# A block of global attention and six local layers: earlier casts, seven maximum units per head instead of eight, and the last two heads projected from sums kept on the chip

**Trace summary.** One profiled execution on the slowest core, in us unless ns is written; L12 is line 12 of the kernel. 1 busy time (PEld: TensorE's weight loads), 2 busy tenths in 40 slices (PEclk: granted clock), 3 DMA queues, 4 the chain that ended last, 5 costly groups with the idle time before them and its releaser, 6 DMA issues. The chain is left out here.

```text
span 751.4 us, 15957 instructions; the slowest of 8 cores (735.7 to 751.4 us)
## 1 busy us (share of the span) xinstructions
PE 630.1 (84%) x5711; PEld 357.0 (48%) x5711; DVE 547.7 (73%) x1072; ACT 444.3 (59%) x900; POOL 458.8 (61%) x350
## 2 busy tenths in 40 slices
PE   3806978989999989167999888999999999999985
PEld 2402322323333323024666556666667666666664
DVE  6617845856876861089888688888888998888872
ACT  4610534645655657125677666777777787777761
POOL 7561222247635400059878598887988988888750
PEclk9955989999999999669999999999999999999996
DMA  3443145323223200517332344363445436322320
GB/s 101 127 134 102 53 114 174 67 70 91 81 73 95 78 22 25 133 42 210 103 85 72 131 112 114 78 181 85 114 121 165 112 87 195 92 75 68 85 58 12
DMA packets 55912, 73.98 MB, mean 98 GB/s; under 512 B 11290, under 2 KB 37022, under 8 KB 55054
## 3 DMA queue, kind: packets, MB, share of 16 engines
q1 hardware_dynamic: 55834, 72.96, 34.9%
HBM read 54.86 MB, written 18.07 MB: 97 GB/s over the span
## 5 line engine op out<-in xcount | busy, mean ns | idle before, releaser
L1728 DVE TENSOR_REDUCE maxima<-max_ps 128x1 f32<-128x1024 f32 (+1 forms) x128 | 154.7, 1224 | 79.8 <-PE max_ps L1651 39.6
L1715 ACT ACTIVATE probs<-exp_ps 128x448 f32<-128x448 f32 x256 | 124.0, 546 | 134.3 <-PE exp_ps L1673 89.4
L1761 POOL TENSOR_SCALAR kst<-kmask,dcs 12x2048 bf16<-12x2048 bf16 x15 | 81.4, 5429 | 133.2 <-PE exp_ps L1671 118.3
L996 POOL TENSOR_TENSOR rn<-ss,minus_half 128x8 f32<-128x8 f32 x78 | 130.3, 1680 | 23.6 <-DVE ss L797 21.2
L1003 POOL TENSOR_TENSOR t<-t 128x512 f32<-128x512 f32 x78 | 99.4, 1275 | 39.5 <-DVE t L824 39.0
L1671 PE MATMUL exp_ps<-qst,kst 85*128 85x448 bf16 x256 | 80.4, 368 | 22.7 <-DMA qst<-mrow 21.5
L447 PE MATMUL proj_ps<-wqkv,xs 128*128 128x512 f32 x156 | 82.6, 613 | 2.4 <-DVE t L824 1.7
L1651 PE MATMUL max_ps<-kmx,qmx 32*128 32x512 bf16 (+1 forms) x256 | 53.5, 414 | 25.9 <-DMA kst<-k_rows 21.3
L822 DVE TENSOR_TENSOR t<-proj_ps,rot 128x512 f32<-128x512 f32 x78 | 53.5, 686 | 16.5 <-ACT sq L667 16.2
L1671 PEld LDWEIGHTS exp_ps<-qst,kst 85*128 85x128 bf16 x256 | 21.3, 98 | 92.7 <-ACT probs L1715 46.8
L1686 PE MATMUL acc_ps<-probs,vst 128*9 128x448 f32 x512 | 62.9, 564 | 1.2 <-ACT probs L1715 0.9
(11 more groups left out here) (196 smaller groups left out, 1232.0 us busy)
## 6 DMA issues: line engine op xcount, KB each, us to landing
vw<-v_rows SPq DMA_DIRECT2D x38, 512.0 KB, 5.9
v_rows<-vals SPq DMA_DIRECT2D x40, 256.0 KB, 2.1
wqkv<-in_L_ffn_Wqkv SPq DMA_DIRECT2D x6, 1536.0 KB, 8.5
band<-lines SPq DMA_DIRECT2D x16, 288.0 KB
kst<-k_rows SPq DMA_DIRECT2D x16, 288.0 KB
ctx_rows<-stage SPq DMA_DIRECT2D x16, 224.0 KB
wo_l<-in_L_ffn_Wo SPq DMA_DIRECT2D x6, 512.0 KB, 10.7
k_rows<-parts SPq DMA_DIRECT2D x4, 512.0 KB
```

The source lines that it names most:

```text
L996: pool.tensor_tensor(rn[:, c, :], ss[:, c, :], minus_half[:, 0:HC], ALU.pow)\
L1715: act.activation(probs[step % PROBS][:, :], exp_ps[:, step % RING, 0:FRAME], ACT.Exp)\
L1728: dve.tensor_reduce(maxima[first:P, h % 2, qt, half:half + 1], max_ps[j % 2][first:P, :, :], AX.XY, ALU.max)\
L1761: pool.tensor_scalar(kst[h % BUFFERS][0:FAR, :], kmask[:, :], dcs[:, h:h + 1], None, ALU.mult)\
```

**Old kernel.**

- median of 3 runs: 751.67 us (750.45 to 780.98)
- profiled execution: 753.16 us, span 751.4 us on core 4
- spans of the eight cores: 735.7 to 751.4 us
- loads of the first heads begin: 43.8 us
- first maximum product, first exponential product: 55.7 us, 72.5 us
- last exponential product, last copy to `stage`: 301.7 us, 304.0 us
- first `y` for the layers: 325.3 us
- TensorE, VectorE, ScalarE, GpSimd busy: 84%, 73%, 59%, 61%

**Reference program.**

```python
h = _layernorm(x, axis=-1) * (1 + ca) + sa
x = x + ga * _L0_attn_ref(h, Wq, Wk, Wv, Wo, rel_emb)
h = _layernorm(x, axis=-1) * (1 + cb) + sb
x = x + gb * _L0_ffn_ref(h, ...)          # six layers

# in _L0_attn_ref, q, k, v of 16 heads of 8
scores = jnp.einsum('bhqd,bhkd->bhqk', q, k) * SCALING + position_bias
attn = jax.nn.softmax(scores, axis=-1)
ctx = jnp.einsum('bhqk,bhkd->bhqd', attn, v)
return ctx @ Wo.T

# in _L0_ffn_ref
for i in range(DEPTH):
    x = attn_layer(shift_tokens(x), ...) + x      # windows of 32, 16 heads of 64
    x = ffn_layer(shift_tokens(x), ...) + x
```

**Change tried.**

`prepare`: the small first loads are spread over SyncE's and ScalarE's queues; k and q are cast to their first part as their chunks arrive, between the normalisations; the third part is written by VectorE straight from a subtraction; the far-bias rows go on the query side (the key side has plain 0/1 rows, put in once), so that the per-head GpSimd product for `kst` is gone. `attend`: the two units of the first query tile, which has 64 rows, are packed in one (seven units a head, not eight); maxima wait for three loads (`max_in`), exponentials for the other three (`exp_in`); weights and constants load later in the heads and behind the shift; the sums of heads 0 to 13 are loaded in two batches, added, divided and projected inside the heads, and head 14 is projected from `stage`. `attention_end`: head 15 is projected from `stage`, its denominator coming out of the same product as column 128, and the division follows the projection.

```diff
@@ prepare
-            sp.dma_start(wmod[:, :], wmod_in).then_inc(wmod_done, 16)
-            for i, w in enumerate((Wq, Wk, Wv, Wo)):
-                sp.dma_start(w4[:, i, :], w).then_inc(mats_in, 16)
...
+            act.dma_start(wmod[:, :], wmod_in).then_inc(first_in, 16)
+            act.dma_start(slots[:, :], slot_rows).then_inc(first_in, 16)
+            for i, w in enumerate((Wq, Wk, Wv)):
+                act.dma_start(w4[:, i, :], w).then_inc(mats_in, 16)
...
             hat(0)
+            act.wait_ge(w_bank_set, W_TURNED)
...
+            column(0)
             hat(1)
...
+            cast(0, "k0")
             hat(2)
+            column(1)
+            cast(0, "k1")
             hat(3)
...
+            def last_part(piece):
+                dve.wait_ge(cast_done, CASTS.index((1, piece)) + 1)
+                dve.tensor_tensor(part_of(piece, 2), rest_of(piece), part_of(piece, 1), ALU.subtract)\
+                   .then_inc(last_done, 1)
@@ attend
-    UNITS = FRAME_TILES * HALVES
-    LOADS = 5
+    UNITS = FRAME_TILES * HALVES - 1
+    LOADS = 3
...
+                sp.dma_start(qmx[par][:, :], grouped_queries(q_rows, h)).then_inc(max_in[par], 16)
+                sp.dma_start(kmx[par][:, :], grouped_keys(k_rows, h)).then_inc(max_in[par], 16)
+                sp.dma_start(band[par][:, :, :], hankel(lines, h)).then_inc(max_in[par], 16)
+                sp.dma_start(qst[par][0:FAR, :], q_rows[h:h + 1, 0:FAR, :].rearrange("h r n -> (h r) n"))\
+                  .then_inc(exp_in[par], 16)
+                sp.dma_start(qst[par][FAR:SHIFT, :], repeated_queries(q_rows, h)).then_inc(exp_in[par], 16)
+                sp.dma_start(kst[par][FAR:SHIFT, :], repeated_keys(k_rows, h)).then_inc(exp_in[par], 16)
...
-                if h == 1:
-                    load_constants(sp, early, tables)
-                if h == 2:
-                    load_attention_weights(sp, early, ffn, 0)
                 if h + 1 < HEADS:
                     shift(h + 1)
-
-            sp.wait_ge(S["rows_out"], 16 * (HEADS - 1))
-            load_sums(sp, sums, ctx_rows, slice(0, HEADS - 1))
-            store(HEADS - 1)
-            sp.wait_ge(S["rows_out"], 16 * HEADS)
+                if h == HEADS - 5:
+                    load_feedforward_weights(sp, early, ffn, 0)
+                for batch in BATCHES:
+                    if h == (batch.stop + 1 if batch.stop < STORED else STORED):
+                        sp.wait_ge(S["rows_out"], 16 * batch.stop)
+                        if batch.start:
+                            sp.wait_ge(S["groups_added"], 4)
+                        load_sums(sp, sums, ctx_rows, batch)
+                if h == HEADS - 9:
+                    load_constants(sp, early, tables)
+                if h == HEADS - 7:
+                    load_attention_weights(sp, early, ffn, 0)
...
+                if unit == PACKED:
+                    for i in range(CHUNKS):
+                        far(OFF, 0, i, i not in covered(0))
+                        mm = far(0, 1, i, True)
+                    mm = near(OFF, 0)
...
+            def project_stored():
+
+                pe.wait_ge(S["den_step"], 6)
+                for t in range(FRAME_TILES):
+                    first, r = frame_places(t)
+                    pe.matmul(stored_ps[first:P, P * t:P * t + P], ctx4[0:HEAD_DIM * STORED, 0, r],
+                              woT[0:HEAD_DIM * STORED, :], start=True, stop=True).then_inc(S["projected"], 1)
...
@@ gpsimd of attend
-            for h in range(1, HEADS):
-
-                after(pool, S["exp_scores"], last_of(h - BUFFERS))
-                pool.tensor_scalar(kst[h % BUFFERS][0:FAR, :], kmask[:, :], dcs[:, h:h + 1], None, ALU.mult)\
-                    .then_inc(far_ready, 1)
...
@@ attention_end
     def project(pe, tiles):
         for t in tiles:
-            first, r = places(t)
-            pe.wait_ge(scaled, t + 1)
-            pe.matmul(out_ps[t][first:P, 0:DIM], ctx4[:, 0, r], woT[:, :],
-                      start=True, stop=True).then_inc(projected, 1)
+            first, r = frame_places(t)
+            pe.matmul(out_ps[t][first:P, :], stage[:, r], wo_last[:, 1, :], start=True, stop=True).then_inc(projected, 1)
...
+def add_head(dve, x, projected, inverse, done, t):
+
+
+    dve.reciprocal(inverse, projected[:, DIM:DIM + 1]).then_inc(done, 1)
+    dve.wait_ge(done, 2 * t + 1)
+    dve.scalar_tensor_tensor(out=x, in0=projected[:, 0:DIM], scalar=inverse, in1=x, op0=ALU.mult, op1=ALU.add)\
+       .then_inc(done, 1)
```

More of the change, by code:

```diff
@@ L323, in last_of @@
             return units.index((layer, FRAME_TILES - 1))
[L326 to L330, removed]
+        x0, rows, last = attention
+        end_gpsimd, end_tensor, end_vector, end_added, y_ready = attention_end(
+            nc, ctx, x0, y, rows, last, minus_half[:, 0:1],
+            [bank[:, :, :].rearrange("p a b -> p (a b)")[:, 0:DIM + 1] for bank in score_ps]
+            + [small_b[:, 0:DIM + 1], small_b[:, DIM + 1:2 * DIM + 2]])
         block = ctx.enter_context(nc.Block())
@@ L1057 @@
 PARTS = 3
-ROUND = 2 * PARTS - 1
 FAR = PARTS * FRAME_TILES
[L1062 to L1071, removed]
+FAR_ROWS = 2 * FRAME_TILES
+FAR_HEADS = 8
+Q_PLACES = ((12, 28, 52), (20, 44), (36,))
+K_PLACES = ((8, 16), (24,), (32,))
+Q_ROWS, K_ROWS = 60, 40
+Q_ROTATED, K_REPEATED = 20, 16
+GROUP_ROWS = FAR_ROWS + 3 * HEAD_DIM
 SHIFT = FAR + PARTS * PARTS * HEAD_DIM
@@ L1153, in prepare @@
[L1153 to L1164, removed]
+        q_ready, k_ready, v_ready = sem("q_ready"), sem("k_ready"), sem("v_ready")
@@ new lines, in prepare, with columns @@
+        cast_done, rest_done, last_done, ones_set = sem("cast_done"), sem("rest_done"), sem("last_done"), sem("ones_set")
+        PIECES = ("k0", "k1", "q", "k2", "k3", "line")
+        CASTS = [(part, piece) for part in range(PARTS - 1) for piece in PIECES]
+        W_TURNED, FAR_BIAS, WO_TURNED = 1, 2, 2 + HEADS // FAR_HEADS
+        MATS = 7
+        SILU_SET, COLS_SET, GATE_SET, WO_SET = 4, 6, 10, 11
+        def columns(piece):
+            c = int(piece[1])
+            return slice(CHUNK * c, CHUNK * c + CHUNK)
@@ new lines, in _, with put_q @@
+            sp.wait_ge(rows_set, 1)
+            for k in kst[1:]:
+                sp.dma_start(k[0:FAR, :], kst[0][0:FAR, :]).then_inc(parts_out, 16)
+            sp.dma_start(k_rows[:, 0:FAR_ROWS, :].rearrange("h r n -> r h n"),
+                         kst[0][0:FAR_ROWS, :].unsqueeze(1).to_broadcast([FAR_ROWS, HEADS, SEQ])).then_inc(parts_out, 16)
+            def put_q(part):
+                for at in Q_PLACES[part]:
+                    sp.dma_start(q_rows[:, at:at + HEAD_DIM, :], parts_q[:, part, :]).then_inc(parts_out, 16)
@@ new lines, in _ @@
+            for g in range(HEADS // FAR_HEADS):
+                sp.wait_ge(w_bank_read, FAR_BIAS + g)
+                sp.dma_start(q_rows[FAR_HEADS * g:FAR_HEADS * g + FAR_HEADS, 0:FAR, :], far_rows[:, g, :])\
+                  .then_inc(parts_out, 16)
+            sp.wait_ge(last_done, PIECES.index("k1") + 1)
+            put_k(PARTS - 1, 0)
+            sp.wait_ge(last_done, PIECES.index("q") + 1)
+            put_q(PARTS - 1)
+            sp.wait_ge(last_done, PIECES.index("k3") + 1)
+            put_k(PARTS - 1, 1)
@@ L1213, in _, with invert_deviations @@
                                base=1 - P, pattern=[[1, P]], channel_multiplier=1).then_inc(ident_set, 1)
+            pool.memset(wo_rows[:, :, :, :], 0.0)
             pool.memset(vst[:, :, :, :], 1.0).then_inc(ones_set, 1)
[L1216 to L1219, removed]
+            def invert_deviations(g):
                 r = slice(LN_TILES * g, LN_TILES * g + LN_TILES)
@@ L1385, in gate @@
                    .then_inc(mod_step, 1)
+            statistics(0)
+            statistics(1)
+            hat(0)
+            dve.wait_ge(mod_ready, 1)
+            dve.tensor_copy(cols[:, 0:1], mod[:, 0:1]).then_inc(mod_step, 1)
+            dve.tensor_scalar(cols[:, 1:2], mod[:, 1:2], 1.0, None, ALU.add).then_inc(mod_step, 1)
+            statistics(2)
+            hat(1)
+            statistics(3)
+            hat(2)
+            dve.wait_ge(bias_ready, 1)
+            dve.tensor_copy(dc[:, 0, :], q_bank[0:FRAME_TILES, 0:HEADS]).then_inc(dc_step, 1)
+            hat(3)
+            rest("k0")
+            rest("k1")
+            column(2)
+            rest("q")
+            rest("k2")
+            rest("k3")
+            rest("line")
+            for piece in PIECES:
+                last_part(piece)
             dve.wait_ge(mats_in, 16 * MATS)
+            dve.wait_ge(mod_ready, 2)
             gate(cols[:, 2:3], mod[:, 2:3], cols[:, 3:4], COLS_SET)
@@ new lines, in _ @@
+            pe.wait_ge(ident_set, 5)
+            pe.wait_ge(mod_step, SILU_SET)
+            pe.wait_ge(first_in, 32)
+            for j in range(3):
+                mm = pe.matmul(mod[:, j:j + 1], wmod[:, DIM * j:DIM * j + DIM], silu[:, :], start=True, stop=True)
+            mm.then_inc(mod_ready, 1)
```

(117 more changed lines are left out.)

487 lines of the change are left out of this document (234 added, 253 removed).

**Effect.** New time over old: 0.9726, so faster.

The changed kernel takes 731.04 us. Medians here are of all executions, while ratios and their intervals leave out those in which the cores of one die ran longer at a lower granted clock (one of 764.1 us here; the others took 729.3 to 731.5 us). The ratio to the kernel before is 0.9726, 95% interval 0.9687 to 0.9765: 2.7% faster, 20.6 us of 751.67. The profiled core spans 728.8 us against 751.4, 22.6 us less.

| stretch | before | after | difference | forecast |
|---|---|---|---|---|
| start to first exponential product | 72.5 us | 67.8 us | -4.7 | -8 |
| from there to the last copy to `stage` (the heads) | 231.5 us | 232.0 us | +0.5 | -7 |
| from there to the first `y` | 21.3 us | 4.2 us | -17.1 | -13 |
| layers to the end | 426.1 us | 424.8 us | -1.3 | 0 |

What follows compares the result with a forecast made beforehand. Before the heads no single engine bounds, in them TensorE with ScalarE in step, at the end a serial chain; six layers unchanged. 751.7 - 8 (start) - 7 (heads) - 13 (end) = 723.7 us; predicted 724, range 712 to 738.

Steps and rivals of the forecast that it cites:

- The end: Last sums' copy to first y: 21.3 us becomes 8 us, 4 for the block's end and about 4 for work; saves 13.
- The heads: Sixteen heads, 230 us: fewer TensorE waits for the shift and a packed unit, against more small loads; saves 7 us.
- The start: Before the heads: 4 us from earlier end of preparation, 4 us from shorter wait and 1.2 us reduction together; saves 8.
- The way to the other side: In the heads: late-queued weights and sums delay shifts, heads start some 2 us late, slower TensorE clock; 757 us; slower: 0.02.

**Why the prediction was right in its direction and wrong about where the time comes from.**

**The outcome and its main cause.** The kernel got 20.6 us faster, 2.7%. The main cause is that the last head's sums no longer go to DRAM and back: in the trace 17.1 us lie at the end of the heads, where it took 21.3 us from the copy of these sums to the first `y` for the layers and now takes 4.2. With the trip put into the changed kernel again this stretch took 13.85 us, so the trip alone is worth 9.6 us there; the kernel as a whole then took 7 us more by its ratio and 10.1 us more on the mean of the cores' spans. The other 7.4 us come from two things that were read but not tried by themselves. The time from store to load fell from 9.9 us before to 5.2 with the trip alone, where fewer loads stood ahead of the store. The chain from the released engine to `y` fell from 7.4 us to 3.6 with the trip and 3.35 without. Against these, load to release took 1.1 us longer with the trip.

**The end, forecast at 13 us: right in mechanism, too small by 4.** The prediction allowed 4 us for the end of a block, taken from the end of the preparation, and 4 us for the work. From the start of the copy to the first projection, the end of the block included, it took 0.86 us, and the work 3.35. After the preparation SyncE had been waiting for its last stores, and here it waits for none; that this is the whole difference wasn't tried.

**The heads, forecast at 7 us: the step that failed.** The prediction said that TensorE sets the pace there, with ScalarE in step, and credited fewer waits for the shift (four tiny DMAs that bring a head's maxima to its exponential products) and one maximum unit less of eight. The heads took 231.5 us before and 232.0 after, 224.6 us both times on the mean of the eight cores. The waits for the shift didn't go: behind the first head they were 21.3 us in nine before and 20.1 us in seven after (waits of TensorE's weight loads). The premise that the weights now stand behind a shift and not ahead of it missed that they stand ahead of the next one. What paced the heads, before and after, is the shift behind a head's big load. That load, 0.9 MB, was issued at the start of a head; its tail kept the DMA engines at a busy share of 0.19, three sixteenths, until the next load was issued, 12.3 us after its own issue; a shift issued 4.9 us behind the load's start released its products 10 us later. Away from the weights every second head began 1 to 3 us late, and TensorE's granted clock then fell to 0.5 for some us. The quick heads are shorter than before (12.3 us for 12.8), but the next head had to wait for the same landing, so that two heads together took 27.6 to 28.1 us (27.5 before).

Two experiments with the same work show it. With the load moved behind the shift, the changed kernel took 715.3 us and its heads 213.7. With the order kept and the two loads whose outermost dimension is 3 issued in pieces whose outermost dimension is 24, it took 705.1 us, its heads 209.1, though the queue has four DMAs more per head. The same pieces in the kernel before brought 18 us. The load moved behind the shift made the kernel before slower, 773.3 us: its shift waits all but went, its maxima, which wait for all of a head's loads, waited 11.7 us more, and TensorE was busy 22 us longer in the heads at a mean granted clock of 0.86 for 0.95, for a reason that stays open. The Trainium skill, page "DMA: Bandwidth & Descriptors", section "Why a DMA increments its semaphore by 16 and not by 1", says that a copy is split over the largest number of engines, up to 16, that divides the slowest dimension of both sides; by that rule it is 3 for these loads before the split and 12 after it. The trace agrees with the 3: a tail at 0.19 without the split, and none at that level but a last 0.25 falling to 0.11 with it. The 12 can't be read from a row by itself.

**What the change did for the heads is real but was covered.** With the loads split in both kernels the times are 733.1 and 705.1 us, and the heads 216.4 and 209.1: 7.3 us (8.3 on the mean of the cores), about 0.5 us for each of sixteen heads. That this is the size that the prediction gave is luck, as it had drawn its 7 us mainly from the waits for the shift and called the saving of the packed unit small. Whether the packed unit or another part of the change makes a head 0.5 us shorter wasn't tried. The wait was on view: 21.3 us in nine waits for the shift were read as something that the change of order would mend, and their cause, the head's own load ahead of the shift, was not looked for.

**The start, forecast at 8 us, brought 4.7** (3.1 on the mean of the cores). The first maximum came 10.6 us sooner, but the first shift stood behind the loads of three heads, which the prediction had seen and priced too low: it was ready at 55.2 us, issued at 58.1 and released the product at 67.8. From its issue that is 9.7 us, and 5.7 before. With head 2 loaded behind that shift the product came at 60.8 us, 7 us sooner, and the kernel took 728.3 us, a gain within the spread: most of it went to a wait of 5.3 us at the next head, for the same reason.

**The way to the other side**, a kernel made slower by the weights and sums that are queued late in the heads, didn't come about. The weights do cost time: after the load of the attention weights a head waited 6.6 us for its shift, after the feedforward weights 3.6 us. But before, the waits behind the constants and the attention weights were 4.4 and 3.5 us, and the sum of all waits for the shift is about the same; placing the weights otherwise wasn't tried. That the sum came out only 5.4 us from the forecast in the traces is luck in part: the heads and the start fell short by 7.5 and 3.3 us, and the end and the layers gave 4.1 and 1.3 us more.

**What to carry to other kernels.**

When a stage has a repeated small wait for a tiny transfer, look first at what was issued ahead of it in the same queue, and at the DMA busy share while it waits: a low share that stays at a few sixteenths is a sign that a few engines may carry a tail. Then either put the small transfer ahead, which took 16 us off the changed kernel but made the kernel before slower, or give the large ones an outermost dimension of many rows, which took 26 us off the one and 18 us off the other with no work removed; the whole change brought 20.6. Here work taken off the engines inside the loop paid only when the landing that ended the loop's wait moved as well.

**What was not expected of the hardware.**

- Splitting two loads of 72 rows in three DMAs of 24 rows each costs four more issues per head, about 0.45 us each (1.33 us for three), and still took 26 us off the kernel (731.0 to 705.1).
- From the start of the last copy to the next block's first product, the end of the block included, it took 0.86 us where no DMA was being waited for, and the end of a block took about 4 us (39.9 to 43.8) where stores were.
- Moving loads later made the kernel before 3.3% slower and the changed kernel 2% faster; one difference between them is that the maxima wait for all five loads of a head in the one and only for the three they read in the other, and that this is the cause wasn't tried.
